# Expert tiles of 256 slots, two sends in flight, another block order, and one block's rotation moved behind the experts

**Profile.** How to read it: one execution, slowest core, us unless ns; L and a number is a source line. 1 busy time by engine, 2 the same in 40 slices (tenths; PEclk the granted TensorE clock), 3 DMA queues, 4 the chain that set the end, 5 groups by cost and what they waited for, 6 DMA issues and landing times.

```text
span 400.6 us, 7289 instructions
## 1 busy us (share of the span) xinstructions
PE 366.8 (92%) x1966; PEld 278.8 (70%) x1967; DVE 230.9 (58%) x594; ACT 238.3 (59%) x447; POOL 154.0 (38%) x155
## 2 busy tenths in 40 slices
PE   1779899969989999999968999999999999999991
PEld 1565586556555656656526999999999999999740
DVE  3888458778986867858562333334334334333676
ACT  0765994752565746666434666666666676676420
POOL 3004600000277877776500344444444434445100
PEclk9989999989999999999996999999999999999997
DMA  6999000000012122156111122222222222221596
GB/s 158 316 291 272 15 2 0 0 2 0 7 47 82 58 80 75 47 145 209 49 27 28 55 56 60 67 60 60 65 62 60 58 62 66 62 64 33 152 298 200
DMA packets 50594, 34.53 MB, mean 86 GB/s; under 512 B 6032, under 2 KB 46864, under 8 KB 50576
## 3 DMA queue, kind: packets, MB, share of 16 engines
q1 hardware_dynamic: 44256, 23.77, 23.5%
q0 software_dynamic: 4352, 8.99, 6.7%
q10 hardware_dynamic: 1968, 1.55, 1.2%
HBM read 17.83 MB, written 16.47 MB: 86 GB/s over the span
## 4 chain that ended last, share of the span: by engine, by line
PE 72%; DVE 11%; ACT 9%; issue 4%; DMA 2%; ACTq 1%; POOL 0%; DVEq 0%; SPq 0%
PE bank L1281 16%; PE bank L1009 10%; PE bank L1010 9%; PE bank L1011 9%; PE bank L1262 8%; PE bank L1103 8%; PE bank L1089 4%; ACT base_qk L482 4%; PE bank L1109 3%; PE bank L1255 2%; PE bank L1066 2%; DVE work L756 2%; ACT work L477 1%; DVE qk_lo L767 1%; DVE work L762 1%
## 5 line engine op out<-in xcount | busy, mean ns | idle before, releaser
L996 POOL DMA_INDIRECT results<-work,dest x72 | 68.9, 958 | 106.3 <-DVE work L911 104.5
L987 POOL DMA_INDIRECT slots_in<-work,slot_i x64 | 69.9, 1092 | 79.3 <-issue 77.4
L1281 PEld LDWEIGHTS bank<-wdn,work 128*128 128x128 f32 x576 | 75.1, 191 | 6.0
L1281 PE MATMUL bank<-wdn,work 128*128 x576 | 75.7, 274 | 0.0
L911 DVE TENSOR_SCALAR work<-bank,row_sum 128x128 f32<-128x128 f32 x72 | 25.2, 350 | 83.7 <-PE bank L1281 83.7
L1103 PE MATMUL bank<-kern,v 128*128 128x512 f32 x128 | 58.7, 593 | 0.0
L592 ACT ACTIVATE work<-bank 128x512 f32<-128x512 f32 x72 | 43.2, 600 | 15.3 <-PE bank L1262 15.3
L598 ACT ACTIVATE work<-bank 128x512 f32<-128x512 f32 x72 | 43.1, 598 | 8.9 <-PE bank L1011 3.5
L1262 PE MATMUL bank<-cst,work 128*128 128x128 f32 x288 | 44.0, 276 | 0.0
L586 ACT CAST sx_hi<-bank 128x128 fp32r<-128x128 f32 x72 | 19.0, 266 | 31.4 <-PE bank L1255 31.4
L1103 PEld LDWEIGHTS bank<-kern,v 128*128 128x128 f32 x128 | 22.7, 190 | 20.6 <-issue 20.6
(11 more groups left out here) (162 smaller groups left out, 652.2 us busy)
## 6 DMA issues: line engine op xcount, KB each, us to landing
slots_in<-zeros SPq DMA_DIRECT2D x1, 4752.0 KB, 22.2
slot_x<-slots_in SPq DMA_DIRECT2D x36, 132.0 KB
work<-in_L_ffn_W_up SPq DMA_DIRECT2D x8, 256.0 KB, 3.2
wdn<-in_L_ffn_W_down SPq DMA_DIRECT2D x4, 512.0 KB, 7.0
wup_hi<-results SPq DMA_DIRECT2D x8, 256.0 KB, 5.0
wup_lo<-results SPq DMA_DIRECT2D x8, 256.0 KB, 5.2
out<-x_all SPq DMA_DIRECT2D x8, 256.0 KB, 3.1
results<-work,dest POOLq DMA_INDIRECT x72
```

The source lines that it names most:

```text
L987: pool.indirect_dma_start(slots_in, bass.IndirectOffsetOnAxis(slot_i[:, k, t:t + 1], 0), xs1[:, t, at], None, element_offset=k * 2).then_i ...
L996: pool.indirect_dma_start(results, bass.IndirectOffsetOnAxis(dest[:, at:at + 1], 0), slot_y[:, k, :], None).then_inc(returned[k], 16)
L1281: last = pe.matmul(P_Y[h][:, 0:D], hid_t[:, h, rows], wdn[:, of, c, :].rearrange("p a d -> p (a d)"), start=(c == 0), stop=(c == HC - 1))
```

**Starting point.**

| what | value |
|---|---|
| median of 3 runs | 402.08 us (401.18 to 405.04) |
| profiled execution, its own time | 402.41 us |
| its span | 400.6 us |
| TensorE matmul busy | 366.8 us, 92% |
| TensorE weight load busy | 278.8 us, 70% |
| VectorE busy | 230.9 us, 58% |
| ScalarE busy | 238.3 us, 59% |
| GpSimd busy | 154.0 us, 38% |
| TensorE's share of the chain that ended last | 72% |
| HBM traffic | 17.83 MB read, 16.47 MB written |

**Task.**

```python
# attention: x is the layer-normed input, normalised once more inside
uv = silu(xn @ uv_w.T + uv_b)                 # 2 x 256 + 128 columns
u, v, base = split(uv)
q, k = rope(base * gamma + beta)              # two pairs of scale and shift on one base
kernel = square(relu(q @ k.T / sqrt(128) + w[rel]))
attn = (u * (kernel @ v)) @ o_w.T + o_b + x
# experts: 8 of them, top 2 of a sigmoid router, hidden width 512
probs = sigmoid(x @ W_router); topk = top_k(probs, 2); weights = topk / (sum + 1e-6)
ffn = square(relu(x @ W_sh_up)) @ W_sh_down                       # shared expert
for e in range(8):
    ffn += combine[:, e] * (square(relu(x @ W_up[e])) @ W_down[e])
out = tokens + attn + ffn        # x above is layernorm(tokens)
```

**Patch.**

- A tile has 256 slots (PAIR = 2 tiles of 128), so at most 39 of them; the slot table has 78 rows of 128 in place of 72.
- In the expert stage the up product is turned round: weights are the stationary operand, slots the moving one, in four chunks of 256 columns, so that the hidden rows come out transposed. The four transposes of the hidden rows are gone. ScalarE takes both relus and the square of the first half, VectorE the square of the second.
- The up weights of a tile's expert are loaded in the stage, four tiles ahead, and split there for each tile; the splits in blocks 3 to 6 are gone.
- Each of the two slot buffers holds one tile of 256 slots.
- Of GpSimd's sends two are in flight in place of four. The first return of a step waits for the transposes of that step, the second for the up products of the step.
- In a block TensorE makes u, then the shared expert's first products, then v; v's bias follows the split of q and k on VectorE; the routing weights move from the end of block 1 to block 2.
- The rotation of block 7 runs behind the experts on VectorE, in place of ahead of them.

```diff
@@ -27,13 +27,14 @@
 START = 1
 
 
-SLOT_TILES = TOPK * NT + NE
+PAIR = 2
+TILES = (TOPK * NT * P + NE * (PAIR * P - 1)) // (PAIR * P)
+SLOT_TILES = PAIR * TILES
...
@@ -91,7 +92,9 @@
         ow = sb("ow", [P, 2 * D])
         shup_hi, shup_lo = sb("shup_hi", [P, H], F32R), sb("shup_lo", [P, H], F32R)
         shdn = sb("shdn", [P, HC, D])
-        wup_hi, wup_lo = sb("wup_hi", [P, NE, H], F32R), sb("wup_lo", [P, NE, H], F32R)
+        w_hi, w_lo = sb("w_hi", [P, 2, H], F32R), sb("w_lo", [P, 2, H], F32R)
+        region = sb("region", [P, (B - 2) * TOPK * T])
+        w_raw = region[:, 0:4 * H].rearrange("p (b h) -> p b h", b=4)
         wdn = sb("wdn", [P, NE, HC, D])
 
...
-            if b == 0:
-                RING += gates + up + values
-                RING += values + [rt[5], up[0], rt[6], up[1]] + gates + [rt[7]]
-                RING += values + up + gates
+            RING += gates + ([rt[5], up[0], rt[6], up[1], rt[7]] if b == 1 else up) + values
             RING += [("qk0", b), ("qk1", b), ("qk2", b), ("qk3", b), ("sh2", b), ("sh3", b)]
             RING += [("fin", b - 1)] if 0 < b < LAST else []
             if b == 0:
...
@@ -274,11 +262,12 @@
 
         P_AV, P_OUT, P_ROUTE = banks[4:6], banks[6], banks[7]
 
-        P_SX, P_UP, P_HT, P_Y = (banks[0], banks[7]), banks[1:3], banks[3:5], banks[5:7]
-
-        LAG_UP, LAG_HT, LAG_DN, LAG_BACK = 1, 3, 4, 5
-        STEPS = SLOT_TILES + LAG_BACK
-        UNROLL = 8
+        P_SX, P_UP, P_Y = (banks[0], banks[7]), (banks[1:3], banks[3:5]), banks[5:7]
+
+        LAG_UP, LAG_DN, LAG_BACK = 1, 2, 3
+        STEPS = TILES + LAG_BACK
+        UNROLL = 4
+        IN_LOOP = TILES // UNROLL - 1
 
         class Tile:
...
@@ -353,42 +343,54 @@
             sp.dma_start(ob_c[:, :], o_b.rearrange("(p a) -> p a", a=1), allow_slow_non_contiguous=True).then_inc(ld["ob"], 16)
             sp.dma_start(shdn[:, :, :], w_sh_down.rearrange("(c p) d -> p c d", p=P)).then_inc(ld_shdn, 16)
 
-            def load_up(r):
-                if r >= 2:
-                    sp.wait_ge(w_lo_made, r - 1)
-                sp.dma_start(stage[:, r % 2, :], w_up[r - 1]).then_inc(ld_w[r], 16)
-
-            load_up(1)
-            load_up(2)
             sp.wait_ge(zeros_set, 1)
             sp.dma_start(slots_in_v, zeros[:, :].unsqueeze(1).broadcast_to([P, SLOT_TILES, ROW_W])).then_inc(zero_filled, 16)
-            for r in range(3, ROUNDS):
-                load_up(r)
 
             sp.wait_ge(routed, 1)
             for e in range(0, NE, 2):
                 sp.dma_start(wdn[:, e:e + 2], w_down[e:e + 2].rearrange("e (c p) d -> p e c d", p=P)).then_inc(ld_wdn, 16)
 
 
+            ids = [sp.alloc_register(f"up_expert{k}") for k in range(UNROLL)]
+
+            def owners(first, n):
+                sp.load(ids[:n], owner[0:1, ds(first, n)])
+                return [sp.snap(r, min_val=0, max_val=NE - 1) for r in ids[:n]]
+
+            def load_up(j, e):
+                sp.dma_start(w_raw[:, j % 4, :], w_up[ds(e, 1)].rearrange("a p h -> p (a h)")).then_inc(ld_w[j % 4], 16)
+
+            def load_slots(j, at):
+                sp.dma_start(slot_x[:, j % 2], slots_in_v[:, at, :]).then_inc(ld_slots[j % 2], 16)
+
+            for j, e in enumerate(owners(0, UNROLL)):
+                load_up(j, e)
             for lane in range(IN_FLIGHT):
                 sp.wait_ge(tokens_sent[lane], 16 * TOPK * NT // IN_FLIGHT)
-            n_pairs = SLOT_TILES // 4
-
-            def load_group(at, h):
-                sp.dma_start(slot_x[:, h], slots_in_v[:, at, :]).then_inc(ld_slots[h], 16)
-
-            for h in range(2):
-                load_group(slice(2 * h, 2 * h + 2), h)
-
-            with sp.Fori(0, n_pairs - 1) as i:
-                for h in range(2):
-                    sp.wait_ge(sx_turned, i * 4 + (2 * h + 2))
-                    sp.wait_ge(dest_made, i * 4 + (2 * h + 2))
-                    load_group(ds(i * 4 + (2 * h + 4), 2), h)
+            for j in range(2):
+                load_slots(j, slice(PAIR * j, PAIR * j + PAIR))
+
+            with sp.Fori(0, IN_LOOP) as i:
+                experts = owners(i * UNROLL + UNROLL, UNROLL)
+                for j in range(UNROLL):
+                    sp.wait_ge(sx_turned, i * UNROLL + (j + 1))
+                    sp.wait_ge(dest_made, i * (PAIR * UNROLL) + PAIR * (j + 1))
+                    load_slots(j, ds(i * (PAIR * UNROLL) + PAIR * (j + 2), PAIR))
+                    sp.wait_ge(w_lo_made, i * UNROLL + (j + 1))
+                    load_up(j, experts[j])
+            done = IN_LOOP * UNROLL
+            experts = owners(done + UNROLL, TILES - done - UNROLL)
+            for s in range(done, TILES - 2):
+                sp.wait_ge(sx_turned, s + 1)
+                sp.wait_ge(dest_made, PAIR * (s + 1))
+                load_slots(s, slice(PAIR * (s + 2), PAIR * (s + 3)))
+                if s + UNROLL < TILES:
+                    sp.wait_ge(w_lo_made, s + 1)
+                    load_up(s, experts[s - done])
 
 
             for r in range(4):
-                sp.wait_ge(returned[r], 16 * n_pairs)
+                sp.wait_ge(returned[r], 16 * ((TILES + 1 - r // PAIR) // 2))
             for b in range(B):
                 fetch(sp, b, 0)
...
+                    u_silu(b)
                 if route == 1:
                     routing_copied(5)
                 shared_relu(b, 0)
                 if route == 1:
                     routing_copied(6)
                 shared_relu(b, 1)
-                v_silu(b)
-                if not first:
-                    u_silu(b)
                 if route == 1:
                     routing_copied(7)
+                v_silu(b)
                 shared_square(b, 0)
                 shared_square(b, 1)
                 if 0 < b < LAST:
                     output_out(b - 1)
                 if route == 1:
...
@@ -576,26 +575,26 @@
 
 
             act.wait_ge(mixed, START + LAST)
-            act.wait_ge(w_lo_made, ROUNDS)
 
             def step(s, j, _):
                 if s.exists():
                     act.wait_ge(sx_turned, s.plus(1))
                     if s.is_at_least(2):
-                        act.wait_ge(up_done, s.plus(-1))
-                    act.copy(sx_hi[:, j % 2 * P:j % 2 * P + P], P_SX[j % 2][:, 0:P]).then_inc(sx_hi_made, 1)
-                n, h = s.back(LAG_HT), (j - LAG_HT) % 2
-                if n.exists():
-                    act.wait_ge(hid_turned, n.plus(1))
-                    if n.is_at_least(2):
-                        act.wait_ge(dn_done, n.plus(-1))
-                    act.activation(hid_t[:, h, :], P_HT[h][:, :], ACT.Square).then_inc(hid_t_made, 1)
+                        act.wait_ge(up_done, s.plus(-2, by=2))
+                    act.copy(sx_hi[:, j % 2, :], P_SX[j % 2][:, 0:PAIR * P]).then_inc(sx_hi_made, 1)
+                    act.wait_ge(ld_w[j % 4], s.back(j % 4).plus(16, by=4))
+                    act.copy(w_hi[:, j % 2, :], w_raw[:, j % 4, :]).then_inc(w_hi_made, 1)
                 n, h = s.back(LAG_UP), (j - LAG_UP) % 2
                 if n.exists():
-                    act.wait_ge(up_done, n.plus(1))
                     if n.is_at_least(2):
-                        act.wait_ge(hid_turned, n.plus(-1))
-                    act.activation(hid[:, h, :], P_UP[h][:, :], ACT.Relu).then_inc(relu_done, 1)
+                        act.wait_ge(dn_done, n.plus(-2, by=2))
+                    for m in range(2):
+                        act.wait_ge(up_done, n.plus(m + 1, by=2))
+                        act.activation(hid_t[:, h, 2 * m:2 * m + 2, :].rearrange("p c s -> p (c s)"), P_UP[h][m][:, :], ACT.Relu)\
+                           .then_inc(relu_done, 1)
+                    act.wait_ge(relu_done, n.plus(1, by=2))
+                    kept = hid_t[:, h, 0:2, :].rearrange("p c s -> p (c s)")
+                    act.activation(kept, kept, ACT.Square).then_inc(hid_a_made, 1)
 
             expert_steps(act, step)
...
@@ -815,8 +815,10 @@
             def turn(b, first, last, route):
                 if 0 < b < LAST:
                     gate(b - 1)
+                qk_split(b)
                 v_bias(b)
-                qk_split(b)
+                if route == 2:
+                    routing_weights()
                 if route == 0:
                     statistics(2, 12, 20)
                     dve.wait_ge(ld["bias"], 16)
@@ -837,8 +839,6 @@
                     routing_counts()
                 if route == 3:
                     routing_owners()
-                if 3 <= route < LAST:
-                    weights_lo(2 * route - 5)
                 if not last:
                     second_rows_lo(b + 1)
                 if 0 < b < LAST:
@@ -850,14 +850,12 @@
                 if route == 2:
                     routing_tiles()
                     routing_slots()
-                if 3 <= route < LAST:
-                    weights_lo(2 * route - 4)
+                if b < LAST - 1:
+                    rotate_base(b + 1)
                 if not last:
```

(238 more changed lines are left out.)

25 lines of the change are left out of this document (6 added, 19 removed).

**Outcome.** The edit saved 2.4% of the run time.

The change made the kernel faster: 391.47 us (median of 4, 390.91 to 393.74) against 403.06 us (median of 4, 401.18 to 405.04); ratio 0.976, 95% interval 0.972 to 0.980. The profiled execution took 391.36 us with a span of 389.5 us. I had forecast 401 us, 387 to 412.

A forecast was written before the change was run, and what follows sets the result against it. It took the round of a slot buffer, 7.9 us for two tiles, to bound the experts; 402 + 1 + 3 - 2 + 2.5 - 4 = 402.5 us, set to 401 since the one load measured may have been slow; range 387 to 412.

The forecast's parts named there:

- TensorE needs less for 256 slots: Expert stage: TensorE takes 3.45 us per tile against 4.27 us for two old ones; alone 135 us, 18 us less.
- The stage is held by the round of a slot buffer: Expert stage: two buffers, each refilled behind its step's last down product; a round takes 7.9 us for two tiles.
- The experts stay level or lose a little: Expert stage: 39 tiles at 3.94 us make 154 us against 153 us, plus 3 us for filling and draining.
- filling and draining the new stage: Ends of the expert stage: filling and draining two longer steps adds 3 us.
- Loads of 2.3 us would give 387 us: Slot loads in the expert stage: landing in 2.3 us in place of about 3.2 us, the kernel takes 387 us.
- Loads stretched by the weight loads behind them: Expert stage, strongest way to slower (slower: 0.27): 256 KB weight loads stretch slot loads to 3.9 us, step 4.3, kernel 415 us.
- The rotation: Block 7's rotation, three operations of 1.22 us: leaves the experts' start (-2 us), goes before block 7's scores (+2.5 us).
- The block order saves 4 us: Blocks 1 to 6: block order, and routing weights behind the split, may save 4 us of stalls.
- Two sends in flight fit into the slack: Before the experts: two sends in flight should fit in the slack there, with no time added.

**Why the prediction was right in its range and wrong in its middle.**

The main cause of the measured gain is the expert stage, here taken from the first transposes of slots to the end of the last down product: with tiles of 256 slots it took 148.9 us in place of 159.3, and that is 10.5 of the 11.1 us by which the span fell. TensorE has less to do, and although it waits for a slot buffer at every second tile, 39 tiles at 3.74 us (146 us) are 7.5 us less than 72 old ones at 2.13 us (153.4 us). The other 3 us lie in filling and draining the stage and in single stretched steps. The rest of the change does not carry the gain. The old expert stage, its weight splits left in the blocks, with only the new block order, the moved rotation and two sends in flight took 406.8 us against 403.5 us, 1% slower; with four sends in flight it took 404.6 us against 401.5.

**TensorE needs less for 256 slots: right.** I had counted 3.45 us of TensorE time for a tile, against 4.27 us for two old ones, because the hidden rows need no transposes. With four slot buffers, where TensorE waits for no load, a step took 3.43 us.

**The stage is held by the round of a slot buffer: right.** A buffer is loaded again only behind the destinations, and these stand behind the step's last down product. A round goes from that product over the issue and the load to the next product that the load made possible, and two buffers make two tiles in it. In the kernel after a load ends the wait in the chain round after round, and with four buffers in place of two the kernel took 385.9 us in place of 391.5 (0.958 and 0.976 of the kernel before), with no load left in the stage's chain. The Trainium skill, in Trainium Kernel Development and Optimization (Best Practices), says to double-buffer in order to overlap DMA with compute; here two buffers were not enough, and the four-buffer run shows it by 5.6 us.

**The experts stay level or lose a little: wrong, and this is the step that failed.** I had put them at +4 us and they measured -10.5. Two terms were mis-sized. The larger part, about 8 us, is the price of a tile. I had put a round at 3.45 + 1.23 + 3.2 = 7.9 us and a tile at 3.94. The round measured 7.5: product 3.79, then 1.25 to the issue, 2.36 for the load and 0.12 to the start. The term that failed in it is the load. I had taken 3.15 us from the one load that stood in the chain of the kernel before, and although I suspected that it was a slow one I moved the forecast by only 1.5 us for it. It was the slowest of the 34 loads issued within that stage; the other 33 landed in 2.1 to 2.3 us. The chain shows only loads that somebody had to wait for, and that kernel waited for hardly any. So the change did not make the loads faster: after it they took 2.1 to 2.5 us. The Trainium skill's page DMA: Bandwidth & Descriptors (Anatomy of one DMA) gives 2.0 us plus the bytes at 436 GB/s, for transfers issued by GpSimd. By that page of the Trainium skill 132 KB would take 2.3 us, an estimate; these loads are issued by SyncE, and the 2.36 us measured agree with it, the 3.15 us do not.

The other 6 us are in the old stage. I had added 3 us for filling and draining the new stage and nothing for the old one, which I took as 72 x 2.13 = 153 us. The 3 us were right: 148.9 us are 3 more than 39 x 3.74. But the old stage took 159.3 us, 6 more than 72 x 2.13; its first down product started 8.0 us behind its first transposes, against 7.6 us in the new one. A price that both stages pay had been charged to one alone.

**Loads of 2.3 us would give 387 us: the condition came true, the time did not.** The loads took that long and the kernel took 391.5 us, so there is luck in the range. With the measured load and everything else as I had it, a tile costs 3.52 us and my sum comes to 386 us. Errors of opposite sign lie between that and 391.5: the tile that had waited took 3.79 us to its down product in place of 3.45 (0.43 us for its transposes and 0.27 for its first up product, where the four-buffer kernel took 0.22 and 0.12) and 0.12 more to start, some 9 us over 39 tiles; the start of the experts came 3 us later than I had added up; and the old stage was 6 us longer than I had counted.

**Loads stretched by the weight loads behind them: did not happen.** I had given 415 us for the case in which the 256 KB weight loads make a slot load take 3.9 us. A weight load follows each slot load by half a microsecond, and no slot load of the stage took more than 2.5 us.

**The rotation: right.** I had said that it leaves the start (2 us) and goes to the tail (2.5 us). With the rotation alone put back the stretch from block 5's second values to the experts is 1.8 us longer (15.4 us in place of 13.6), the tail is 2.5 us shorter, and the kernel takes 392.2 us, the same within the spread.

**The block order saves 4 us: wrong.** Block 5's second values come 1.2 us earlier than before the change (194.73 us in place of 195.89), and in the execution with the rotation put back only 0.1 us earlier. A later block's period fell from 23.67 to 23.49 us. What was won around the routing mostly went into making up for the first block, behind which the output products began at 64.00 us in place of 61.33. The weight splits left these blocks in the same change; what each of the two is worth was not separated.

**Two sends in flight fit into the slack: right for the whole change, but only just.** The last send starts at 201.9 us in place of 196.9, and TensorE's wait at the experts' start is for the end of block 6, not for slots. In one execution of the kernel without spaced returns it was for slots, 2.6 us. Where the old weight splits stay in the blocks, the sends last until 209.6 us and hold the experts back. Why they are slower there was not isolated.

**What to carry to other kernels.**

Before pricing a faster stage by the engine that bounds it, follow one buffer once round: last reader, issue, landing, first use, divided by the buffers. Where that is longer than the engine's work, add buffers, and expect that the next stage behind (here the returns) takes part of it back. Don't take a transfer's price from a chain in which it stands once: a chain picks the late ones. And measure the old stage between the same two points as the new one, so that filling and draining stand on both sides of the difference.

**What the runs showed of the hardware.**

A load of 132 KB from HBM into SBUF landed in a median of 2.2 to 2.3 us in the expert stage of all seven kernels: with two or four buffers, with or without a 256 KB load issued half a microsecond behind it, and with indirect returns going on, spaced or not. Single loads took longer: up to 2.5 us in the kernel after, 2.7 us with the returns not spaced, 2.9 us with the rotation put back, 3.15 us in the kernel before, and 3.8 and 4.2 us in the old expert stage with the new order and four sends in flight. What held these up was not isolated.

GpSimd's indirect sends went on average every 1.5 us with two in flight (64 of them from 107.4 to 201.9 us, 47 waits for a landing, 25.2 us) and every 1.41 us with four (3 waits, 1.9 us).
